# A hybrid layer stack: VectorE takes the larger of two tokens' squares ahead of a guard sum of 256 columns, and the first weights are asked for when rows 0 and 2 have landed

**Trace summary.** One profiled execution on the slowest core, in us unless ns is written; L12 is line 12 of the kernel. 1 busy time (PEld: TensorE's weight loads), 2 busy tenths in 40 slices (PEclk: granted clock), 3 DMA queues, 4 the chain that ended last, 5 costly groups with the idle time before them and its releaser, 6 DMA issues.

```text
span 2049.6 us, 56363 instructions; the slowest of 8 cores (2045.7 to 2049.6 us)
## 1 busy us (share of the span) xinstructions
PE 1968.1 (96%) x21439; PEld 965.0 (47%) x21439; DVE 928.7 (45%) x1749; ACT 1460.2 (71%) x1475; POOL 639.7 (31%) x820
## 2 busy tenths in 40 slices
PE   7999999999999999999999999998999999999998
PEld 3444454445444444444444444444444444444444
DVE  5556358543532233333464468874532233333222
ACT  2646774595099988999879243431099979999797
POOL 3766454521242013233432022221331022223330
PEclk9999999999999999999999999998999999999999
DMA  5464326343110031110336703233200010111331
GB/s 126 62 124 100 79 52 159 81 105 94 52 33 12 2 68 38 33 33 23 125 133 131 120 1 124 83 119 112 69 13 12 2 33 32 34 39 45 127 123 63
DMA packets 51301, 144.27 MB, mean 70 GB/s; under 512 B 6240, under 2 KB 12384, under 8 KB 50784
## 3 DMA queue, kind: packets, MB, share of 16 engines
q1 hardware_dynamic: 29808, 109.10, 15.6%
q0 software_dynamic: 19504, 31.46, 10.5%
q10 hardware_dynamic: 1728, 0.11, 0.1%
HBM read 138.55 MB, written 33.55 MB: 84 GB/s over the span
## 4 chain that ended last, share of the span: by engine, by line
PE 80%; ACT 7%; issue 5%; DVE 4%; POOL 3%; DMA 0%; ACTq 0%; DVEq 0%; POOLq 0%; SPq 0%
PE psx L1161 19%; PE psd L1133 18%; PE psd L1076 9%; ACT MISC L1210 6%; PE psd L1093 6%; PE psd L1097 6%; PE psd L1069 5%; PE psx L1076 4%; PE psx L1093 2%; PE psx L1069 2%; PE psx L1097 1%; PE psd L1054 1%; PE psd L1079 1%; POOL MISC L1589 1%; DVE MISC L1466 1%
## 5 line engine op out<-in xcount | busy, mean ns | idle before, releaser
L1210 ACT ACTIVATE MISC<-psd,NEGC 128x1024 bf16<-128x1024 f32 x1312 | 1343.1, 1143 | 344.6 <-PE psd L1133 226.5
L1161 PE MATMUL psx<-VT,MISC 128*128 128x65 bf16 x10368 | 536.3, 194 | 23.3 <-ACT MISC L1210 12.9
L1161 PEld LDWEIGHTS psx<-VT,MISC 128*128 128x128 bf16 x10368 | 393.7, 97 | 315.6 <-issue 310.6
L1133 PE MATMUL psd<-XA,KT 64*128 64x256 bf16 x4096 | 386.3, 273 | 17.6 <-ACT MISC L1210 14.0
L1133 PEld LDWEIGHTS psd<-XA,KT 64*128 64x128 bf16 x4096 | 129.4, 94 | 284.0 <-issue 272.9
L1552 POOL TENSOR_TENSOR MISC<-KT 128x512 bf16<-128x512 bf16 x96 | 101.3, 1056 | 480.5 <-DVE KT L1321 259.0
L1076 PE MATMUL psd<-XB,MISC 128*128 128x512 bf16 x768 | 226.7, 379 | 1.5 <-DVE MISC L1349 1.3
L1406 DVE RECIPROCAL RC<-psx 128x4 f32<-128x4 f32 x192 | 34.5, 180 | 275.5 <-PE psx L1161 273.9
L1069 PE MATMUL psd<-W,XB 128*128 128x512 bf16 x384 | 106.7, 379 | 0.0
L1595 POOL TENSOR_TENSOR XB<-XB 128x1024 f32<-128x1024 f32 x32 | 75.0, 2351 | 100.0 <-DMA XB<-Xs 100.0
L1097 PE MATMUL psd<-XA,KT 128*128 128x512 bf16 x456 | 105.3, 379 | 0.0
(11 more groups left out here) (193 smaller groups left out, 2305.7 us busy)
## 6 DMA issues: line engine op xcount, KB each, us to landing
Xs<-XA SPq DMA_DIRECT2D x32, 512.0 KB, 2.7
XB<-Xs SPq DMA_DIRECT2D x32, 512.0 KB, 3.4
XA<-xin SPq DMA_DIRECT2D x16, 512.0 KB, 4.5
MISC<-fWk SPq DMA_DIRECT2D x16, 512.0 KB, 4.4
MISC<-fWq SPq DMA_DIRECT2D x16, 512.0 KB, 3.4
MISC<-fWo SPq DMA_DIRECT2D x16, 512.0 KB, 3.6
Xs<-XB SPq DMA_DIRECT2D x16, 512.0 KB, 3.0
XA<-Xs SPq DMA_DIRECT2D x16, 512.0 KB, 3.9
```

The lines of the kernel that those rows point to most:

```text
L1133: ins = mm(pd[:, h * 512 + kb * 256 + q0:h * 512 + kb * 256 + 256], ks[64 * h:64 * h + 64, :], q[64 * h:64 * h + 64, q0:], start=True, sto ...
L1161: ins = mm(o[:, g0:g0 + 65], w, vhead(2 * c["m"] + kb, 2 * p + h), start=c["first"] and kb == 0 and qb == 0 and h == 0, stop=c["last"] and ...
L1210: s_.activation(RING[i % NRING], PSD[P.slot[i]][:], AF.Exp, bias=NEGC[:, nc_:nc_ + 1], scale=ASCALE if L == "a" else 1.0).then_inc(aX, 1)
```

**Old kernel.**

| what | value |
|---|---|
| median of 3 runs | 2052.34 us |
| profiled execution | 2051.48 us |
| its span, slowest core | 2049.6 us |
| TensorE busy | 1968.1 us (96%) |
| ScalarE busy | 1460.2 us (71%) |
| VectorE busy | 928.7 us (45%) |
| GpSimd busy | 639.7 us (31%) |

**Task.**

```python
x = x + attn_a(layernorm(x))   # causal softmax attention, 16 heads of 64
x = x + ffn(layernorm(x))      # attention without a mask, experts by a gate
x = x + attn_b(layernorm(x))   # retention scan with a gate
x = x + ffn(layernorm(x))

def attn_a(x):                 # S = 2048, D = 1024
    q, k, v = (split_heads(x @ W.T) for W in (Wq, Wk, Wv))
    scores = where(causal, q @ k.T * 64 ** -0.5, -inf)
    return (softmax(scores) @ v) @ Wo.T
```

**Change tried.** In the causal layer VectorE takes, in place, the larger of the squares of token i and token i + 256, for 256 i, and the sum over the partitions and the largest of the sums run over 256 columns in place of 512. The result is a bound that is as high as the old one or higher. In the other layers the guard stays as it was. Besides, the first wk and wq are asked for when row block 0 of x has landed, and the first half of wv when row block 2 has landed, in place of after the statistics (ln1) of row blocks 0 and 1.

```diff
         else:
-            group(("N", L, x, p, s), len(ks), prio, ks, "DVE", 0.7)
+            job(("sm", L, x, p, s), "DVE", 0.35, prio - 1000, ks)
+            group(("N", L, x, p, s), 1, prio, [("sm", L, x, p, s)], "DVE", 0.42, each=0.11)
...
-        job(("wv", L, j), "POOL", 1.2, -5.5 if j == 0 else 0.3, [("wq", L, 2, 0)] if j else [("ln1", "x", 1)], 2097152)
+        job(("wv", L, j), "POOL", 1.2, -5.5 if j == 0 else 0.3, [("wq", L, 2, 0)] if j else [("xl", "x", 2)], 2097152)
...
             if i == 0:
-                pre = [("ln1", "x", 0)]
+                pre = [("xl", "x", 0)]
...
-                        t.wait_ge(gSQ, n[("sq", L, x, p, s)])
+                        t.wait_ge(vSM, n[("sm", L, x, p, s)])
...
-                    return mm(o, ONES[:], SQ[P.sqslot[(L, x, p, sets_of(L)[s][i])]], start=st, stop=sp)
+                    w = 256 if L == "a" else CH
+                    return mm(o[:, 0:w], ONES[:], SQ[P.sqslot[(L, x, p, sets_of(L)[s][0])]][:, 0:w],
+                              start=st, stop=sp)
...
-                        ins = v_.reduce_max(KMX[:, kc:kc + 1], o, AX.X)
+                        ins = v_.reduce_max(KMX[:, kc:kc + 1], o[:, 0:256 if L == "a" else CH], AX.X)
...
+                elif k == "sm":
+                    _, L, x, p, s = st
+                    v.wait_ge(gSQ, n[("sq", L, x, p, s)])
+                    a = SQ[P.sqslot[(L, x, p, s)]]
+                    v_.tensor_tensor(a[:, 0:256], a[:, 0:256], a[:, 256:512], ALU.max).then_inc(vSM, 1)
...
                     if L == "a" and j == 0:
-                        g.wait_ge(vL1, n[("ln1", "x", 1)])
+                        g.wait_ge(dXX[2], nd[("xl", "x", 2)])
...
                     if i == 0:
-                        g.wait_ge(vL1, n[("ln1", "x", 0)])
+                        g.wait_ge(dXX[0], nd[("xl", "x", 0)])
```

More of the change, by code:

```diff
@@ L887, in build_program @@
     for e, kind in (("DVE", "ln1"), ("DVE", "ln2"), ("DVE", "pr"), ("DVE", "ba2"), ("DVE", "ba1"),
-                    ("DVE", "bst1"), ("DVE", "bst3"), ("ACT", "bst2"), ("ACT", "ysq"),
+                    ("DVE", "bst1"), ("DVE", "bst3"), ("DVE", "sm"), ("ACT", "bst2"), ("ACT", "ysq"),
                     ("POOL", "rs"), ("POOL", "sq"), ("POOL", "sa"), ("POOL", "mk"), ("POOL", "neg"), ("POOL", "ob"),
@@ L926, in build_program @@
     vG, vLU, vLO, vB1, vB3 = (sem("v_gate"), sem("v_lu"), sem("v_luo"), sem("v_bst1"), sem("v_bst3"))
+    vSM = sem("v_max")
     vA1, vA2, vSF, vNG = sem("v_ba1"), sem("v_ba2"), sem("v_self"), sem("v_ngam")
```

**Effect.** The kernel now needs 0.69% more time.

The changed kernel took 1.0069 of the time before (95% interval 1.0045 to 1.0094): 2068.67 and 2064.26 us against 2050.86 to 2053.43. The profiled execution, 2068.67 us, shows at once that this is not spread over the chip.

What follows compares the result with a forecast made beforehand. The prediction took TensorE columns to bound the causal layer past the start, with room on VectorE. Sum: 2052.3 - 6 (halved sums) + 2 (hop and new order) + 0.5 (start) = 2048.8 us; predicted 2048.5, range 2042 to 2056.

Steps and rivals of the forecast that it cites:

- the later layers: Layers after the causal one: they keep their computation, so no term was counted for them.
- Halved sums: Causal layer, TensorE: half the columns of 64 guard sums removed, 7.2 us of TensorE, about 6 us of it counted as gain.
- The price by columns: Causal layer, TensorE: 512 columns cost 0.226 us, so a sum of 256 should cost about 0.11 us less.
- The maxima: Causal layer guard, VectorE: 64 maxima added, each taking back the about 0.25 us its shorter reduction saves; VectorE's total stays.
- the hop and the new order together: Causal layer guards: extra hop from GpSimd to VectorE ahead of TensorE, plus the planner's new order, 2 us lost.
- The new order of work: The order the planner makes of the change: counted as a loss, within 2 us shared with the hop.
- The start: Start of kernel: K weights asked for about 2.5 us sooner, first projections not earlier; 0 to 1 us lost, 0.5 summed.
- The rival named in the prediction: Causal layer guards: late squares hold VectorE, TensorE idles 0.2 us more at each of 64; about 2058 us; slower 0.23.

**Why the prediction was wrong.**

- **The measured 0.69% is not the work of the change.** The step that failed for it: the later layers were taken to need the time they needed before, because their computation is kept. The prediction put the kernel at 2048.5 us (its own sum says 2048.8) and the measured time lay at 2064 to 2069. In the profiled execution two of eight cores were granted a TensorE clock of 0.81 in place of 1.00 for some 150 us, from 1440 us on, in the last layer. From the gate's matmuls that open that layer, at 1413.7 us, to the end, core 4 took 652.6 us and core 1, which got there at the same time, 634.1: 18.5 us, without which the execution would have taken about 2050 us. Up to the second layer's gate the same two cores were not behind: they began it at 501.3 and 498.7 us, where the eight cores of before began it at 501.7 to 503.6. Run again unaltered, the same kernel took 0.9992 of the time before (0.9959 to 1.0025), and a core's clock fell in 6 of its 13 executions and in 12 of 29 of the kernel before beside it. That makes the chip's clock, not the code, the main cause of the slower result. What sets it off on a given die was not found, and the counts are too small to say that the change has no part in how often it comes; nothing in the profile of before pointed to it, and no term of the prediction allowed for it.
- **With every clock up the change gains 1.7 us** (2050.68 against 2052.40, means over executions in which no core's mean clock was under 0.988), inside 0.2%. The forecast of a gain of 3.8 us was too high. That the time lies in the range of 2042 to 2056 us is in part luck: a gain that was not foreseen, from the new order of work, met a cost of the maxima far over the one allowed for.
- **Halved sums: about 6 us forecast, 6.8 measured** (2048.16 us with 512 columns and 2041.40 with 256, the same order and no maxima). The price by columns, and that TensorE is what the layer is short of, were right: TensorE's idle time up to the second layer was the same in both, 19.8 and 19.4 us on the cores read.
- **The maxima: this step failed too.** It said that VectorE has room, that a maximum costs what the shorter reduction gives back, and that the hop and the new order together cost 2 us. The maxima cost 9.3 us: 2041.40 us without them and 2050.68 with them. Undisturbed, one is as cheap as was thought, 0.28 us against 0.27 saved on the reduction. But on the core read, 18 of 64 took 0.6 to 2.2 us, 16 of these begun inside a square or a mask of GpSimd, and all 64 held VectorE 32.6 us. TensorE then waited 6.9 us at 12 sums, 5.9 of them behind 8 of the long maxima; without the maxima it waits 0.3 us there. That leaves 2.7 us of the 9.3. TensorE's whole idle time up to the second layer is 26.8 us with the maxima and 19.4 without, on the cores read, so little of the rest is in other waits; where it lies stays open. VectorE's busy share of 61%, before, from 60 to 200 us, told nothing of this, since the maximum is made just when GpSimd, busy in 71% of that stretch, goes on to its next square or mask.
- The Trainium skill, "SBUF — State Buffer", section "Who interferes with whom", says that a VectorE instruction with two SBUF inputs contends with a GpSimd instruction that reads SBUF. Its section "Summary: rules for kernel authors" says that the one issued second blocks until the first is done. The trace agrees in 15 of the 16 maxima that began inside a square or a mask: they ended 0.14 to 0.16 us after it, while the reductions from PSUM stayed at 408 to 427 ns. The longest goes beyond the page: begun 0.16 us into a mask, it lasted 2.16 us in place of 0.28, through that mask and also through a square that GpSimd began after it. No run moved GpSimd's work away, so that this lock is the cause is read from the overlap and not shown by itself.
- **The new order of work: charged as a cost, it is a gain.** The order alone, with the guard's work of before, took 2048.16 us, 4.4 less than before. TensorE's idle time up to the second layer fell from 23.8 to 19.8 us on the cores read; which change of place does it was not traced. So 4.4 and 6.8 us are gained, and of these 11.2 the maxima take back all but some 1.7.
- **The start: half a us of loss forecast.** The weights were asked for 2.2 us sooner and the first projections began at 22.03 us in place of 22.00, as argued. The kernel before with these earlier loads alone took 1.7 us more (0.7 to 2.8). The change without them took 2050.68 us, as with them, but in five executions, so a loss of that size beside the guard is neither shown nor excluded.
- **The rival named in the prediction**, TensorE idle at the guards because VectorE is held at the maxima by late squares, is what happened in kind. It was priced at 0.2 us for each of 64 guards; 12 of 64 waited, 0.6 us each. Late squares did hold VectorE, for 14.4 us ahead of 18 maxima, but most of TensorE's wait stands behind maxima that were long themselves.

**What to carry to other kernels.**

Before an elementwise step with two SBUF operands goes to VectorE, look at what GpSimd runs at that moment: here the step kept its price of 0.28 us only where GpSimd was in no square or mask as it began. Where a planner sets the order, run its new order with the old work: here that part alone gained more than the whole change. And read the clock of every core, and the time at a layer's border, before a difference of a per cent is explained by the code.

**What the runs showed of the hardware.**

- The granted clock fell to 0.81 on a pair of neighbouring cores and not on their die: cores 4 and 5 at 0.81 from 1440 to 1590 us with 6 and 7 at 1.00, and in another execution cores 4 and 5 from 50 to 250 us and 6 and 7 at 0.82 from 1900 to 2040. Ahead of the first of these falls TensorE of core 4 was busy for 8.9 of 10 us, at 0.99; from 1600 us on it was granted 1.00 again, busy in all of the 10 us before and after. The Trainium skill, "TensorE: Matmul & The Clock Gate", section "Seeing it yourself", names a limiter that takes a whole die to 13/16 of the clock. The level, 0.81, agrees; that it takes the whole die does not hold in these two executions.
- VectorE's maximum of two 128x256 bf16 operands in SBUF took 0.27 to 0.29 us in 46 of 64 cases on one core. All 16 that began inside a square or a mask of GpSimd took 0.59 to 2.16 us; of nine that began while GpSimd issued a load, two took 0.65 and 1.78 us and seven the short time. The four that began inside one of GpSimd's instructions on single columns (128x1) kept the short time.
